# Four raw buffers and later weight splits in a decoder layer

### What is the reference?

```python
x = x + hgrn(layernorm(x), Wi, Wf, Wg, g_norm_weight, Wo)          # stage 1: gated scan
x = x + by_token_class(layernorm(x), token_ids, ctx, ctx, ctx)     # stage 2: one of 4 experts per token
x = x + mixture(layernorm(x), gate_w, fc1_w, fc1_b, fc2_w, fc2_b)  # stage 3: top 2 of 8 experts

# stage 2, expert e: silu(h @ Wg[e].T) * (h @ Wu[e].T) @ Wd[e].T, the three all being ctx[e]
# stage 3
probs = softmax(x @ gate_w); gate_score, gate_idx = top_k(probs, 2)
combine = (gate_score / sum(gate_score)) one-hot over experts * alpha
h = gelu(x @ fc1_w[e] + fc1_b[e]);  y = h @ fc2_w[e] + fc2_b[e];  out = sum_e combine[e] * y[e]
```

### What was edited?

The raw buffers become four; the fourth lies where matrix 13 will be written, so the high half of matrix 13 waits for the low half of matrix 11. In step j SyncE loads matrix j + 1, not matrix j. ScalarE splits each matrix at the end of its step. GpSimd's power for the late group comes at the end of its step 2, not behind the gather of its step 3. One semaphore is merged with another, with its count raised, to make room for the fourth load semaphore.

```diff
+RAW = (0, 1, 2, 3, 0, 1, 2, 3, 0, 1, 2, 3, 0, 1, 2, 0)
...
-              nc.alloc_sbuf_tensor_at("raw_2", [P, C, D], f32, offset=REG_A + 15 * 8192))
+              nc.alloc_sbuf_tensor_at("raw_2", [P, C, D], f32, offset=REG_A + 15 * 8192),
+              nc.alloc_sbuf_tensor_at("raw_3", [P, C, D], f32, offset=REG_A + 13 * 8192))
...
-        wraw_in = [sem(f"expert_raw_in{k}") for k in range(3)]; w_hi = sem("w_hi"); w_lo = sem("w_lo")
+        wraw_in = [sem(f"expert_raw_in{k}") for k in range(4)]; w_hi = sem("w_hi"); w_lo = sem("w_lo")
-        croot_done = sem("croot_done"); ctx_scaled = sem("ctx_scaled")
+        croot_done = roots_done; ctx_scaled = sem("ctx_scaled")
...
             for j in range(2, NB2 + 2):
                 store_x3(j - 2)
-                if 3 <= j < 2 * E3:
-                    sp.wait_ge(w_lo, j - 2)
-                    sp.dma_start(raw_of[j % 3][:, :, :], matrix(j)).then_inc(wraw_in[j % 3], 16)
+                if j == 2:
+                    sp.wait_ge(x1_stored[BATCH - 1], 16 * TB)
+                    sp.wait_ge(x1n_hi, T16)
+                    sp.wait_ge(x1n_lo, T16)
+                if 3 <= j + 1 < 2 * E3:
+                    wait(sp, w_lo, 1 + max((m for m in range(j + 1) if RAW[m] == RAW[j + 1]), default=-1))
+                    sp.dma_start(raw_of[RAW[j + 1]][:, :, :], matrix(j + 1)).then_inc(wraw_in[RAW[j + 1]], 16)
...
             for j in range(NB3 + 1):
                 if j + 3 < NB3:
                     gather3(j + 3)
-                if j == 3:
-                    second_exp(4)
                 if j in PLACES3:
                     place(*PLACES3[j])
...
                 if j >= 1:
                     add3(j - 1)
+                if j == 2:
+                    second_exp(4)
...
             def high_weights(m):
-                act.wait_ge(wraw_in[m % 3], 16 * (m // 3 + 1))
+                act.wait_ge(wraw_in[RAW[m]], 16 * (RAW[:m].count(RAW[m]) + 1))
+                if m == 13:
+                    act.wait_ge(w_lo, 1 + 11)
...
                 if j + 1 < NB2:
                     turn_in2(j + 1)
-                if 2 <= j < 2 * E3:
-                    high_weights(j - 2)
                 if j < NB2:
                     act.wait_ge(ht2_done, j + 1)
...
-                if 2 * E3 <= j < 2 + 2 * E3:
-
-                    act.wait_ge(w_lo, j - 2)
+                if 2 <= j < 2 + 2 * E3:
+                    if j >= 2 * E3:
+                        act.wait_ge(w_lo, j - 2)
                     high_weights(j - 2)
...
             def scales_of_weights():
-                dve.wait_ge(roots_done, 1)
+                dve.wait_ge(roots_done, 2)
```

More of the change, by code:

```diff
@@ L1177, in high_weights @@
                 act.wait_ge(scales_done, 1)
-                act.activation(one2(wm[:, m:m + 1, 0, :, :]), raw_of[m % 3][:, :, :].rearrange("p c n -> p (c n)"),
+                act.activation(one2(wm[:, m:m + 1, 0, :, :]), raw_of[RAW[m]][:, :, :].rearrange("p c n -> p (c n)"),
                                ACT.Copy, scale=wscale[:, m:m + 1]).then_inc(w_hi, 1)
@@ L1641, in low_weights @@
                 dve.scalar_tensor_tensor(one2(wm[:, m:m + 1, 1, :, :]),
-                                         raw_of[m % 3][:, :, :].rearrange("p c n -> p (c n)"),
+                                         raw_of[RAW[m]][:, :, :].rearrange("p c n -> p (c n)"),
                                          wscale[:, m:m + 1], one2(wm[:, m:m + 1, 0, :, :]),
```

### Where does the old version spend its time?

The page is one execution under the profiler, slowest core; times in us unless marked ns, Lnnn a source line. Parts: engine busy times, 40 slices in busy tenths (PEclk is TensorE's granted clock), DMA queues, the critical chain, the costliest instruction groups (busy, mean ns, idle before and its releaser), DMA issues. The chain is left out here.

```text
span 654.6 us, 10555 instructions
## 1 busy us (share of the span) xinstructions
PE 585.7 (89%) x3073; PEld 376.6 (58%) x3073; DVE 444.1 (68%) x878; ACT 338.7 (52%) x544; POOL 252.6 (39%) x256
## 2 busy tenths in 40 slices
PE   3887998999998899998789879898999999999981
PEld 2765877877886656665446445454545555555530
DVE  6898588788889567888569855665455655565540
ACT  4645756756665166775456535353445444444530
POOL 3020112111113144458558666573444444434421
PEclk9998999999899899999979989999999999999996
DMA  8864644853304847889979367676554554455432
GB/s 314 330 240 142 255 161 172 312 182 140 130 13 136 311 154 260 290 287 186 205 201 275 117 164 97 140 154 127 98 88 93 97 97 79 84 96 91 77 44 32
DMA packets 41717, 105.91 MB, mean 162 GB/s; under 512 B 11968, under 2 KB 12096, under 8 KB 36544
## 3 DMA queue, kind: packets, MB, share of 16 engines
q1 hardware_dynamic: 25440, 55.10, 28.3%
q0 software_dynamic: 14208, 35.46, 25.0%
q10 hardware_dynamic: 2016, 14.68, 6.0%
HBM read 75.60 MB, written 29.62 MB: 161 GB/s over the span
## 5 line engine op out<-in xcount | busy, mean ns | idle before, releaser
L677 POOL DMA_INDIRECT out_rows<-y_rows,slot_row_of_block x39 | 62.2, 1595 | 117.5 <-PE bank L885 43.5
L1889 DVE SCALAR_TENSOR_TENSOR hidden_T<-hidden,scales_i,hidden_T 128x512 f16<-128x512 f32 x39 | 29.4, 753 | 84.7 <-ACT hidden_T L1245 84.7
L1239 ACT ACTIVATE hidden<-bank,fc_bias_of_block,undo 128x128 f32<-128x128 f32 x156 | 58.7, 456 | 48.6 <-PE bank L885 46.3
L722 PE MATMUL bank<-x_norm_T,attn_w 128*128 128x512 f32 x192 | 76.0, 396 | 7.7 <-DVE scan_state L1317 4.8
L723 PE MATMUL bank<-x_norm_T,attn_w 128*128 128x512 f32 x192 | 74.8, 390 | 0.0
L724 PE MATMUL bank<-x_norm_T,attn_w 128*128 128x512 f32 x192 | 74.8, 389 | 0.0
L1186 ACT ACTIVATE x_T<-bank 128x512 f16<-128x512 f32 x39 | 23.3, 597 | 83.5 <-PE bank L885 83.5
L722 PE MATMUL bank<-expert_w,hidden_T 128*128 x156 | 59.7, 383 | 6.0 <-DVE y_rows L1882 5.9
L724 PE MATMUL bank<-expert_w,hidden_T 128*128 x156 | 59.9, 384 | 0.0
L723 PE MATMUL bank<-expert_w,hidden_T 128*128 x156 | 59.8, 383 | 0.0
L722 PE MATMUL bank<-expert_w,x_T 128*128 x156 | 59.5, 381 | 0.0
(11 more groups left out here) (290 smaller groups left out, 1387.0 us busy)
## 6 DMA issues: line engine op xcount, KB each, us to landing
to_measure<-in_expert_w ACTq DMA_DIRECT2D x14, 1024.0 KB, 5.2
raw<-in_expert_w SPq DMA_DIRECT2D x10, 1024.0 KB, 7.4
x_rows_dram<-x_norm SPq DMA_DIRECT2D x27, 256.0 KB, 2.5
ctx_stage<-in_expert_w SPq DMA_DIRECT2D x6, 1024.0 KB, 8.6
attn_raw<-in_ctxT SPq DMA_DIRECT2D x4, 1024.0 KB, 13.0
x_residual<-in_x SPq DMA_DIRECT2D x16, 256.0 KB, 3.5
x_rows_dram<-x_residual SPq DMA_DIRECT2D x16, 256.0 KB, 3.8
x_norm<-in_x SPq DMA_DIRECT2D x3, 1024.0 KB, 6.4
```

The lines of the kernel that those rows point to most:

```text
L677: pool.indirect_dma_start(out=out, out_offset=bass.IndirectOffsetOnAxis(ap=cols[:, j, 1:2], axis=0), in_=yb[:, j % 3, :], in_offset=None, ...
L722: pe.matmul(dst, lhs_lo, rhs[0], start=(n == 0), stop=False)
L1239: act.activation(hg[:, part], ps_ht[:, part], ACT.Gelu, bias=b1j[:, j % 2, c:c + 1], scale=undo[:, 0:1]).then_inc(hg_done, 1)
L1889: dve.scalar_tensor_tensor(hgT[:, 1, :], hg[:, :], h_scale, hgT[:, 0, :], ALU.mult, ALU.subtract).then_inc(hgT_lo, 1)
```

### How fast was the old version?

| What | Value |
|---|---|
| time, median of 3 | 657.28 us (654.61 to 659.91) |
| profiled execution, its time | 656.27 us |
| profiled execution, its span | 654.6 us |
| TensorE (PE) busy | 585.7 us, 89% |
| VectorE (DVE) busy | 444.1 us, 68% |
| ScalarE (ACT) busy | 338.7 us, 52% |
| GpSimd (POOL) busy | 252.6 us, 39% |
| DMA moved | 105.91 MB, mean 162 GB/s |
| loads of raw matrices by SyncE, to landing | 7.4 us and 8.6 us (medians, two destinations) |
| low half of a block's rows, stage 3 (line 1889) | 39 times, 753 ns each |

### What was expected?

TensorE was taken to bound the second stage's per-expert projections, where the change acts. From 657.3 us, 7.5 us (second stage) and 1.0 us (third stage) came off, giving 648.8 us; predicted 649 us, 8 chances in 10 for 643 to 656 us.

### Did it help?

Run time went down by 0.54%.

The changed kernel takes 653.43 us (median of 20 runs, 649.63 to 658.17) against 656.84 us for the kernel before (20 runs, 653.13 to 661.38). The ratio is 0.9946, with a 95% interval of 0.9925 to 0.9967. So it is faster by 0.5%, 3.4 us, and clearly by less than the 8.3 us that were forecast.

What follows compares the result with a forecast made beforehand.

Steps and rivals of the forecast that it cites:

- What bounds the stage: Second stage, per-expert projections: TensorE is the bound, idle 6.60 us after ScalarE waits 6.80 us for a raw matrix.
- The first term: Second stage, 324 to 344 us: removing TensorE's 6.60 us stall and part of the slow-clock stretch gains 7.5 us.
- remark that the transfers stay as many: Second stage: the reason for counting 7.5 us and not the 8.6 us got from 79 matmuls against 138.
- The slow clock: Second stage, 324 to 344 us: granted clock 0.83; part of this stretch goes, counted within the 7.5 us.
- The second term: Third stage: GpSimd's power, ahead of the gather, comes about 1.3 us sooner; 1.0 us counted.
- The danger named for the other side: Earlier loads delay row gathers; two or three 4 us stalls and clock falls give 666 us; over 1% slower: 0.05.

### Why was the prediction wrong?

The main cause of the measured outcome: ScalarE's wait of 6.8 us for a late matrix was one symptom of transfers that 18 indirect scatters of 12-byte rows delay (GpSimd issues them in stage 2 to fill the slot table of stage 3), and the change cured this symptom, not the delay. Without these scatters the kernel before takes 643.06 us and the changed kernel 642.47 us, where the kernel before takes 662.97 us with them on that chip. With GpSimd powers of nearly the same total length in their place (24.5 us against 25.1 us), the three blocks around the stall take 22.8 us, as with nothing in their place (22.7 us), and not the 30.8 us of the changed kernel: the transfers make these blocks long, not GpSimd's time. The change gives back 3.4 us by the medians. The time lies inside the range of 643 to 656 us, but the gain is 3.4 us and not 8.3 us, and it is within 1%, to which the prediction gave 0.35.

Of the 20 us that go with the scatters, the profiles place 16.3 us in stage 2: 10.9 us in the three blocks around the stall (33.6 us with them, 22.7 us without), the rest in the six blocks behind, where GpSimd's time alone costs 4.7 us (47.3 us with powers in their place, 42.6 us with nothing). What is left probably lies behind stage 2, where the runs without scatters gather other rows as well, so its cause is open.

- **What bounds the stage, TensorE held by ScalarE's late matrix: right.** TensorE is full in the blocks ahead of the stall, and the stall of 6.60 us began with a raw matrix that landed late. The changed kernel shows no wait of ScalarE for a matrix.
- **The first term, 7.5 us for that stall with its slow clock: mis-sized; it measured 2.9 us.** From block 9 to block 12 the time fell from 33.6 us to 30.8 us, in one profile of each. The prediction took the whole of the 6.60 us as gained because the wait at its head was removed. But other waits stood behind the same stretch, hidden as long as ScalarE's was the longest: now a scatter of finished rows lands after 17.3 us and delays VectorE and the mask (3.23 us), and a gather lands after 14.7 us (1.22 us more). TensorE's idle times there fell only from 8.7 us to 6.8 us. The prediction's remark that the transfers stay as many saw the danger and took 1.1 us off for it; it should have priced it from the same window (300 us to 330 us), in which the raw loads took 17.6 us to land against 7.4 us in the median of the kernel, and the stores of rows 10.0 us against 2.5 us.
- **The slow clock was given back in part.** The granted clock from 331 us to 336 us was 0.53 in the kernel before, behind 6.6 us of idle TensorE, so nearly all of it at 1.2 GHz. From 331 us to 336 us it is 0.73 in the changed kernel, behind 3.2 us, and 1.00 through the same part without the scatters.
- **The second term, 1.0 us for the earlier power in stage 3: its premise failed.** The prediction had the power come 1.3 us sooner, as it passes the gather. It did pass it: it starts 1.04 us behind the accumulating scatter ahead of it, and not 2.98 us. But this scatter, for which GpSimd waits 6.01 us (4.56 us before) until the one before it has landed, was issued at 414.65 us and not at 412.49 us, and so the power started at 415.69 us (415.47 us before). The blocks 1 to 3 of stage 3 take 22.4 us, not less than the 21.7 us before. Why that scatter came later is open, and the power was not run by itself, so its own share in the time stays open; the traces bear out no gain.
- **The danger named for the other side, earlier loads that hold the row gathers: not borne out.** With the loads sooner alone the time is 661.69 us, ratio 0.9983 (0.9943 to 1.0023), no loss that can be measured, and with the splits later alone, loads as before, TensorE waits longer for row gathers (8.3 us) than with the loads sooner (7.0 us). The loads have a share in the delay, though: with three quarters of each later load left out the three blocks take 27.3 us and not 30.8 us. But 4.6 us of the 8.1 us above the undisturbed 22.7 us stay.
- **Which part gained: open.** The loads sooner alone measured 0.9983 (0.9943 to 1.0023), which leaves room for no gain and for the whole 0.5%; the splits later alone measured 1.0020 (0.9980 to 1.0061), which leaves at most 0.2%. Each removes ScalarE's wait. The 0.5% was measured with all parts together, on another chip.

What makes a small scatter so harmful is not shown. The Trainium skill, page "DMA: Bandwidth & Descriptors", section "Specifications", says that below 512 bytes a DMA engine does a read-modify-write. The kernel's rows of 12 bytes fall under that, and their removal took the median landing of a 1 MB load from 14.7 us to 5.4 us, which agrees in its direction; no run here changed the width of the row, so that the width is the cause stays open.

Also open is why the delay begins and ends where it does. The first of these scatters is issued at 292.4 us in the kernel before, and the blocks up to 9 take their usual 7.5 us to 7.7 us. And 8 of the 18 are issued only from 342 us to 372 us, in the changed kernel too, where transfers land much sooner again than from 300 us to 330 us:

```profile
ctx_stage<-in_expert_w SPq DMA_DIRECT2D x1, 1024.0 KB, 7.7
x_rows_dram<-x_norm SPq DMA_DIRECT2D x3, 256.0 KB, 5.3
slots_dram<-slot_row_of_choice,place_of_choice POOLq DMA_INDIRECT x8, 5.8
```

Only one 1 MB load is issued in these 30 us, against four from 300 us to 330 us. So the scatters are needed for the long delay, as the runs without them show, but they do not cause it wherever they are issued. The 1 MB loads have a part in it (27.3 us with a quarter of each, 30.8 us with all); what the rest of it is stays open.

### What carries over to other kernels?

Before a wait for a transfer is removed, look how long the other transfers of that window take to land. If all are two or more times slower than elsewhere, the wait may be a symptom: here an earlier load with a later split left 6.8 us of TensorE's 8.7 us of idle time, in waits for the next late transfers. An instruction moved ahead of its neighbour starts sooner only if what stands ahead of both does not come later: read the idle time of the instruction ahead of it too.

### What was not expected of the hardware?

- 18 scatters of 128 rows of 12 bytes, 27.6 KB in all (18 x 128 x 12 bytes), go with about 20 us of 663 us. Of these 4.7 us are GpSimd's time, and 3 to 4 us lie outside stage 2 and may come from the other rows that stage 3 gathers without them. With them in the changed kernel, 1 MB loads from another queue took 14.7 us to land in the median of 300 us to 330 us, and a 256 KB store 11.5 us; without them 5.4 us and 2.1 us.
- The times spread less without them on one chip: 657.35 to 668.33 us with them (the kernel before, 23 runs), 641.89 to 642.83 us and 642.20 to 644.31 us without (the two kernels, 4 runs each). That the scatters cause the spread is not shown: with powers in their place, on another chip, four runs spread from 644.24 to 649.99 us.
- The same kernel took 656.84 us on one chip, 662.97 us on a second and 664.69 us on a third.
